# Layer 2 of a two-layer recurrent block: the next element's key products split around the first feed-forward products

**Profile.** One profiled execution on the slowest core, in us unless ns is written; L12 is line 12 of the kernel. 1 busy time (PEld: TensorE's weight loads), 2 busy tenths in 40 slices (PEclk: granted clock), 3 DMA queues, 4 the chain that ended last, 5 costly groups with the idle time before them and its releaser, 6 DMA issues.

```text
span 2046.6 us, 60836 instructions
## 1 busy us (share of the span) xinstructions
PE 1737.7 (85%) x23044; PEld 1255.9 (61%) x23060; DVE 1278.7 (62%) x3518; ACT 996.8 (49%) x2242; POOL 222.3 (11%) x235
## 2 busy tenths in 40 slices
PE   6999999997889888985989889896889898888662
PEld 4666665655566665662766666764666666666552
DVE  5676777675666666645767766766666766765212
ACT  2444444444545545544555566553555454555332
POOL 0000000000000000011110011101111110110112
PEclk9899999999999999987999999998999999999786
DMA  4222222222121121213222222210122211111563
GB/s 141 86 95 95 95 95 95 95 95 84 59 74 51 44 74 55 91 54 98 65 69 70 61 73 81 61 34 24 61 65 65 65 58 55 49 51 39 201 205 110
DMA packets 97580, 160.62 MB, mean 78 GB/s; under 512 B 14730, under 2 KB 66058, under 8 KB 94091
## 3 DMA queue, kind: packets, MB, share of 16 engines
q1 hardware_dynamic: 88170, 135.05, 20.0%
q0 software_dynamic: 9248, 23.17, 3.7%
HBM read 96.45 MB, written 61.69 MB: 77 GB/s over the span
## 4 chain that ended last, share of the span: by engine, by line
PE 52%; DVE 15%; ACT 11%; issue 11%; SPq 5%; DMA 3%; POOL 1%; another core or an unknown queue 1%; DVEq 0%; POOLq 0%; ACTq 0%
PE psum L920 5%; PE psum L777 4%; PE psum L799 3%; PE psum L910 3%; PE psum L1225 3%; PE psum L1115 3%; PE psum L1213 2%; PE psum L808 2%; PE psum L959 2%; PE psum L1012 2%; PE psum L844 2%; PE psum L1140 2%; PE psum L848 2%; PE psum L1005 2%; PE psum L1044 2%
## 5 line engine op out<-in xcount | busy, mean ns | idle before, releaser
L1455 ACT ACTIVATE pts<-psum 128x512 f32<-128x512 f32 x192 | 99.1, 603 | 171.4 <-PE psum L959 170.9
L684 POOL DMA_INDIRECT rows<-h,recA x64 | 64.2, 1003 | 850.4 <-DVE recA L1680 721.6
L1942 DVE TENSOR_REDUCE mneg<-psum 128x2 f32<-128x512 f32 (+1 forms) x192 | 119.0, 681 | 54.7 <-PE psum L939 35.2
L920 PE MATMUL psum<-wa,xT_s 128*128 128x512 f32 x256 | 126.8, 642 | 0.0
L799 PE MATMUL psum<-txT,wt 128*128 128x128 f32 x864 | 117.2, 278 | 6.0 <-DVE st L1949 3.0
L1074 PE MATMUL psum<-xT_s,wa 128*128 128x256 f32 x512 | 115.7, 379 | 0.0
L708 POOL DMA_INDIRECT rows<-xn,recC x32 | 36.3, 1133 | 727.3 <-DVE recC L2122 627.6
L799 PEld LDWEIGHTS psum<-txT,wt 128*128 128x128 f32 x864 | 109.3, 196 | 9.2 <-issue 4.3
L1074 PEld LDWEIGHTS psum<-xT_s,wa 128*128 128x128 f32 x512 | 96.1, 190 | 13.2 <-issue 0.8
L920 PEld LDWEIGHTS psum<-wa,xT_s 128*128 128x128 f32 x256 | 51.0, 210 | 53.3 <-issue 52.9
L808 PE MATMUL psum<-wt,tg 128*128 128x128 f32 x528 | 79.1, 280 | 5.3 <-DVE tg L1647 5.3
(11 more groups left out here) (276 smaller groups left out, 4275.8 us busy)
## 6 DMA issues: line engine op xcount, KB each, us to landing
wt<-in_wB SPq DMA_DIRECT2D x84, 384.0 KB, 2.9
outs<-pbd SPq DMA_DIRECT2D x16, 1024.0 KB, 8.0
wt<-in_wD SPq DMA_DIRECT2D x24, 578.0 KB, 3.5
wa<-in_wD SPq DMA_DIRECT2D x15, 578.0 KB, 3.5
tx<-rows SPq DMA_DIRECT2D x132, 64.0 KB, 2.8
outs<-ty SPq DMA_DIRECT2D x132, 64.0 KB, 1.6
rows<-pbd SPq DMA_DIRECT2D x64, 128.0 KB, 1.8
rows<-pbd SPq DMA_DIRECT2D x8, 1024.0 KB, 3.9
```

The source lines that it names most:

```text
L920: mm(bank(f"{name}{t}{c}"), xnT[:, t * P:(t + 1) * P], wqkv0[:, off + c * 512:off + (c + 1) * 512], start=True, stop=True).then_inc(*fills ...
L1455: af(pT[:, n, :], bank(f"e{n}"), ACT.Exp, scale=float(HD) ** -0.5).then_inc(*frees(f"e{n}"))
L1942: ins = v.tensor_reduce(mneg[:, int(n >= 4), col:col + hs], sc, AX.X, ALU.max, negate=True)
```

**Old kernel.**

- time, median of 3 runs: 2049.4 us (2047.13 to 2050.38)
- the profiled execution's own time: 2048.55 us
- its span in the profile: 2046.6 us
- granted TensorE clock, mean: 0.956
- TensorE busy (PE): 1737.7 us, 85%
- VectorE busy (DVE): 1278.7 us, 62%
- ScalarE busy (ACT): 996.8 us, 49%
- GpSimd busy (POOL): 222.3 us, 11%
- chain that ended last: PE 52%, DVE 15%, ACT 11%, issue 11%

**Computes.**

```python
xn = layer_norm(x, ln1_w, ln1_b)
q, k, v = heads(xn @ Wq), heads(xn @ Wk), heads(xn @ Wv)       # 16 heads of 64
q, k = l2_normalize(q), l2_normalize(k)
alpha = heads(sigmoid(xn @ Wg + bg))
o = chunk_gla(q, k, v, alpha)                                  # chunks of 64 tokens
x = x + o @ Wo
h = layer_norm(x, ln2_w, ln2_b)
x = x + gelu(h @ W1 + b1) @ W2 + b2                            # 128 -> 512 -> 128
```

**Change tried.** The key products of the next element are no longer all behind the first feed-forward products. Groups 0 and 1 (four products, two banks) come between the transposes of the norm and the wait for VectorE's scaling; groups 2 and 3 stay behind `f1`. The list of bank uses follows the same order, so `lk0`, `lk1` and `f0`, `f1` change places in the ring. The orders of ScalarE and VectorE are the same as before, and so are the segments without a next element.

```diff
-    def first_qk(name):
+    def first_qk(name, pairs=range(4)):
         if "P" in stages:
-            names.extend([f"{name}{j}" for j in range(4)])
+            names.extend([f"{name}{j}" for j in pairs])
...
         first_qk("lq")
         names += ["z2T"]
+        first_qk("lk", (0, 1))
         names += ["f0", "f1"]
-        first_qk("lk")
+        first_qk("lk", (2, 3))
         tile_step(6)
...
-            def products(name, off):
+            def products(name, off, pairs=range(4)):
 
-                for j in range(4):
+                for j in pairs:
                     pe.wait_ge(*emptied(f"{name}{j}"))
                     for a in range(2):
                         pr = 2 * j + a
...
                 last.then_inc(*fills("z2T"))
+                if "P" in now["stages"]:
+                    products("lk", INNER, (0, 1))
                 pe.wait_ge(*read_out("z2T"))
                 for j in range(2):
                     pe.wait_ge(*emptied(f"f{j}"))
...
                     last.then_inc(*fills(f"f{j}"))
                 if "P" in now["stages"]:
-                    products("lk", INNER)
+                    products("lk", INNER, (2, 3))
                 tile_step(6)
```

**Estimate beforehand.** The prediction took ScalarE's unbroken work and the waits for VectorE, not TensorE, to bound these elements. A gain left over of 0 to 2 us and a cost of at most 1.5 us summed to about nothing: 2048.8 us, range 2044.5 to 2052.0.

**Outcome.** About level: a run takes 0.3% more time than it did.

| | before | after |
|---|---|---|
| time, median of 35 runs each | 2049.85 us | 2056.02 us |
| ratio after / before | | 1.003, 95% interval 1.0021 to 1.0039 |
| span of the profiled execution | 2046.6 us | 2054.5 us |
| TensorE, VectorE, ScalarE busy | 1737.7, 1278.7, 996.8 us | 1736.2, 1278.8, 997.5 us |

The kernel is slower by 0.3%, 6.2 us between the medians, with the same instructions on every engine. The lines of `kernel.py` moved by one to three: L1239 is L1242 now, L2136 is L2139, L2145 is L2148, L1792 is L1795, L1248 is L1251, L1084 is L1085, L1088 is L1089, L1097 is L1098, L808 is L809.

The account below looks back on a forecast made before the run.

Parts of the forecast that it names:

- The moved key products fill the stop ahead of the feed-forward products: In 15 of 16 layer-2 elements, four key products (1.8 us) fill TensorE's stop; key products end 1.1 to 1.3 us earlier.
- Nearly all of that comes back as waiting: At the next element's start and the last tile product, TensorE's waits grow by nearly all of 17 to 19 us.
- The feed-forward products come 0.4 us later and hold up the Gelus: After the norm in layer 2, later feed-forward products delay the third Gelu 0 to 0.1 us per element, at most 1.5 us.
- Sum: about nothing: Over the whole kernel, a gain left over of 0 to 2 us against a cost of at most 1.5 us.

**Why the prediction was wrong.**

The prediction was 2048.8 us, between 2044.5 and 2052.0, with a difference within 0.2% as the likeliest outcome. Measured were 2056.02 us against 2049.85 us, 0.3% slower.

**The main cause of the loss: the granted clock falls at the start of elements with layer-2 tiles.** The change brings TensorE to the end of an element 0.9 us earlier, where it has to wait for VectorE's copy and sum whatever it does, and the stop grows from 1.75 to 2.65 us. Around the end of the longer stop the clock went to 1.2 GHz for most of the next 3.5 us in four of seven elements (granted 0.52 to 0.66, and 1.00 in all seven before). Eight matmul instructions took 1.98 us and not 1.09 us, and by the second group of products each of these elements was 1.4 to 1.6 us behind: 6.0 us in all, where the medians differ by 6.2 us. Over the whole element a little of that is made up: the three of the four without another delay took 1.0 to 1.2 us longer than before.

The experiments hold it from four sides. With the split in these elements alone the kernel took the whole loss (ratio 1.0031, falls in seven of seven), with the split in the elements with layer-1 tiles alone it was as fast as before (1.0001, 0.9989 to 1.0013). With 1.0 us of repeated products put into the stop of the changed kernel the clock fell at no start and the time went from 2056.0 to 2043.9 us; the same products made the kernel before 4.7 us faster too, so some 7.5 of these 12.2 us are left for the falls. And in the kernel before, with no split, leaving 1.0 us of products out ahead of the stop brought falls at five of seven starts and made the kernel 5.6 us slower (1.0026), although TensorE had less to do.

The mean granted clock agrees over many executions, and not in the single profiled pair. It was 0.9520 for the changed kernel and 0.9558 for the kernel before, over 37 and 35 executions; by their spans that is about 197 and 181 us at half speed, 16 us more. Where the traces show the clock down for about 3.4 us of a 3.5 us window (granted 0.52) some 1.5 us are lost, so 16 us make an estimated 7 us. In the two profiled executions the means are 0.955 and 0.956, because the kernel before has stretches at half speed elsewhere that the changed one lacks.

The Trainium skill's page "TensorE: Matmul & The Clock Gate", section "HAM oscillation — how this bites in real kernels", describes the pattern with waits for DMA: TensorE idles long enough, its clock halves, and the next burst starts slow. The trace agrees in kind, with half clock behind a stop; but here the wait is for VectorE, the clock fell with stops of 2.65 us, shorter than the waits of 3 to 5 us that the page's example has, and it did not fall at every one.

Point by point:

- The moved key products fill the stop ahead of the feed-forward products: right. 10.8 us of waits for VectorE's scaled norm became 0.6 us.
- Nearly all of that comes back as waiting: right. TensorE reached the end of these elements 0.9 us earlier, where 1.1 to 1.3 us were forecast. The wait at the start of the next element grew from 12.1 to 18.5 us in the seven elements with layer-2 tiles, and the one ahead of the last tile product from 0.18 to 0.71 us in an element with layer-1 tiles. In the elements with layer-2 tiles the Gelus, the squares and the key copies kept their places.
- The feed-forward products come 0.4 us later and hold up the Gelus by 0 to 0.1 us an element, at most 1.5 us in all: right in size for the sum and too low for the single element. In the profiled execution three elements had their last Gelus 0.26, 0.57 and 0.84 us late, together 1.7 us, and four none; the split in just these elements cost nothing that can be measured.
- "Sum: about nothing": this is the step that failed. The sum counted a longer wait off the critical path as free. It has a price of its own, because the engine that waits longer may come back at half clock, and what it does first after the wait is on the critical path. That term, 0 in the prediction, was 6 us. The rows at hand showed that the change could only lengthen the longest stop of these elements (12.1 us in seven of them) and that the mean granted clock was 0.956, so a fall could have been named as a way to the slower side; that 2.65 us would be enough for one, no row showed.
- The new bank order made the second feed-forward products wait for a key copy, 6.7 us in seven elements, which the prediction did not name. It cost nothing that can be measured: the split in the elements with layer-1 tiles alone had 5.3 us of it at a ratio of 1.0001.

What stays open: four of the seven stops of 2.65 us were followed by a fall in one trace and seven of seven stops of the same length in another, so something beside the length decides it. The clock also fell at different moments, from the last half microsecond of the stop to 1.6 us behind the first product. The repeated products made the kernel before 4.7 us faster too (0.9977, 0.9966 to 0.9989), without a fall at these starts in the one trace of it to show for it. The profiled stage of the changed kernel is 8.5 us longer, and these falls are at most 6.0 us of it; two further stops of TensorE, 1.7 and 1.8 us among the products of L1141, are in that stage too and not in the trace before. The profile puts them down to issue. One of 1.6 us stands in the trace with the split in the elements with layer-1 tiles alone, in an element that was not changed, so they are left as scatter with no cause shown.

**What to carry to other kernels.**

Work that is moved forward on an engine that is not last does not vanish, it gathers as one longer stop at the next meeting point: before moving it, add up that stop and look at what runs straight behind it, since that is what pays if the clock falls. Two short stops (0.64 and 1.75 us) were cheaper here than one of 2.65 us. Where the windows view shows fewer matmul instructions at the same busy time with a granted clock under 1.00 behind a wait, try filling the wait with harmless repeated products; here 1.0 us of them in each of seven elements brought the kernel from 2056.0 to 2043.9 us. Run the same filler in the kernel before as well: here it gained 4.7 us with no fall in sight, which the first comparison alone would have put down to the clock.

**What the runs showed of the hardware.**

- Added matmuls can make a kernel faster and removed ones slower: seven times four repeated products took the changed kernel from 2056.0 to 2043.9 us, and seven times four left out took the kernel before from 2044.9 to 2050.5 us.
- A stop of about 2.65 us on TensorE, directly behind dense work at full clock, with one short mask product shortly before its end, was enough for the granted clock to go to half in 4, 7 and 5 of 7 cases; with stops of 1.76 us and less no fall was seen at this place in four traces.
- At 1.2 GHz a busy TensorE looks as busy as before: 3.39 us of 3.50 in both cases, with 15 matmul instructions and with 27. Only the granted clock and the count tell them apart.
